# Reciprocal row sums of the feed-forward attention spread over rows by bf16 products of 48 rows

## The diff under test

In the feed-forward layers, 16 fp32 products per tile (64 columns of weights, made from one column of `rinv` repeated, against the fp32 identity) give way to eight bf16 products against a constant. GpSimd splits `rinv` into three bf16 parts whose sum is exact, in four operations. One product with the bf16 identity turns the parts to 48 rows by 128 queries, ScalarE copies them to SBUF as bf16, and each of the eight products picks with a 0/1 matrix of 48 by 128 the three parts of two heads. The turning takes the slot that `spread` had; `spread` moves one frame later, `project` stays. The constants add 1024 bf16 columns to the `masks` input. The planner of the shared banks gets new figures, so banks can be given out otherwise.

```diff
+B_SPREAD = B_BASE + E
+PARTS = 3
+B_END = B_SPREAD + QB * P
...
+    side = key // DH
+    for n in range(QB):
+        head = 8 * (n // 4) + 4 * (n % 4 // 2) + 2 * side + n % 2
+        masks += [((query < PARTS * H) & (query % H == head)).astype(f32)]
...
-               turn_p0=(0.65, 1.5), turn_p1=(0.65, 4.0), spread=(0.7, 2.0), project=(2.0, 1.0), turn_h=(0.4, 2.0),
+               turn_r=(0.15, 0.8), turn_p0=(0.65, 1.5), turn_p1=(0.65, 4.0), spread=(0.4, 2.0), project=(2.0, 1.0), turn_h=(0.4, 2.0),
...
+            if ffn:
+                steps[4 * lt + 6].append((0, "turn_r", lt))
             for half in range(self.halves):
-                steps[4 * lt + (6 if ffn else 7)].append((0, "spread", self.halves * lt + half))
+                steps[4 * lt + 7].append((0, "spread", self.halves * lt + half))
...
+                    if kind == "turn_r":
+                        pe.wait_ge(*S.at("split_step", 4 * tile + 4))
+                        last = pe.matmul(misc[0:PARTS * H, 0:P],
+                                         rinv_parts[:, lt % 2, :, :].rearrange("p a h -> p (a h)"),
+                                         mk[:, B_ID:B_ID + P], start=True, stop=True)
+                    elif kind == "spread":
+                        pe.wait_ge(*S.at("rT_ready" if L.ffn else "rinv_ready", tile + 1))
                         if L.ffn:
                             for n in range(4):
-                                for side in range(2):
-                                    h = 8 * half + 4 * (n // 2) + 2 * side + n % 2
-                                    last = pe.matmul(misc[DH * side:DH * side + DH, n * P:(n + 1) * P],
-                                                     rinv[:, lt % 2, h:h + 1].broadcast_to([P, DH]), ident,
-                                                     start=True, stop=True)
+                                at = B_SPREAD + (4 * half + n) * P
+                                last = pe.matmul(misc[:, n * P:(n + 1) * P], mk[0:PARTS * H, at:at + P],
+                                                 rinvT[:, lt % 2, :], start=True, stop=True)
...
+                    if kind == "turn_r":
+                        act.wait_ge(*S.at("misc_full", use + 1))
+                        act.activation(rinvT[:, lt % 2, :], misc[0:PARTS * H, 0:P], ACT.Copy).then_inc(S["rT_ready"], 1)
...
+                def split_inverse(k, lt):
+                    tile = 4 * k + lt
+                    step = 4 * tile
+                    whole, parts = rinv[:, lt % 2, :], rinv_parts[:, lt % 2, :, :]
+                    pool.wait_ge(*S.at("rinv_ready", tile + 1))
+                    pool.tensor_copy(parts[:, 0, :], whole).then_inc(S["split_step"], 1)
+                    pool.wait_ge(*S.at("split_step", step + 1))
+                    pool.tensor_tensor(rinv_rest[:, :], whole, parts[:, 0, :], ALU.subtract).then_inc(S["split_step"], 1)
+                    pool.wait_ge(*S.at("split_step", step + 2))
+                    pool.tensor_copy(parts[:, 1, :], rinv_rest[:, :]).then_inc(S["split_step"], 1)
+                    pool.wait_ge(*S.at("split_step", step + 3))
+                    pool.tensor_tensor(parts[:, 2, :], rinv_rest[:, :], parts[:, 1, :], ALU.subtract)\
+                        .then_inc(S["split_step"], 1)
...
                         for b, par in norms_at(L, f, -3, 2):
                             root(b)
+                        if L.ffn:
+                            for kk, lt in at_slot(frame, (6, 10, 14, 18)):
+                                split_inverse(kk, lt)
```

More of the change, by code:

```diff
@@ L94 @@
 B_BASE = B_ONE + P
-B_END = B_BASE + E
+B_SPREAD = B_BASE + E
+PARTS = 3
+B_END = B_SPREAD + QB * P
 def shape_constants():
@@ L160 @@
     stats=(2, 2), moments=(2, 2), pow_ready=(2, 1), rstd=(1, 1), xn_ready=(2, 0), normed=(2, 2), xT_ready=(1, 1),
-    misc_full=(28, 11), rot_ready=(0, 4), sine_ready=(5, 0), cosine_ready=(5, 0), swapped0=(40, 0), swapped1=(40, 0), swapped2=(40, 0), swapped3=(40, 0),
+    misc_full=(30, 11), rot_ready=(0, 4), sine_ready=(5, 0), cosine_ready=(5, 0), swapped0=(40, 0), swapped1=(40, 0), swapped2=(40, 0), swapped3=(40, 0),
     q_ready=(4, 1), kT_ready=(0, 1), k_ready=(1, 4),
@@ L164 @@
     pT_full=(8, 8), pT_ready=(8, 8), pT1_ready=(4, 4), yraw_ready=(8, 2), y_full=(0, 2), sink_diff=(2, 2), sink_shift=(2, 2),
-    sink_exp=(2, 2), denom=(2, 2), inverse=(0, 2), rinv_ready=(2, 2), null_step=(0, 2), yT_ready=(4, 2), vz_zero=(0, 1),
+    sink_exp=(2, 2), denom=(2, 2), inverse=(0, 2), rinv_ready=(2, 2), split_step=(8, 0), rT_ready=(2, 0), null_step=(0, 2), yT_ready=(4, 2), vz_zero=(0, 1),
     base_ready=(1, 0), x1_ready=(2, 2), square_ready=(2, 0), rms_step=(2, 0), h2_ready=(2, 0), h2T_ready=(2, 0),
@@ L314, in freed_by @@
             return "null_ready", 2 * b + arg + 1
+        if kind == "turn_r":
+            return "rT_ready", 4 * k + arg + 1
         if kind == "spread":
@@ L390, in build @@
         rinv = sb("rinv", [P, 2, H])
+        rinv_parts = sb("rinv_parts", [P, 2, PARTS, H], BF16)
+        rinv_rest = sb("rinv_rest", [P, H])
+        rinvT = sb("rinvT", [PARTS * H, 2, P], BF16)
         rinv_wide = sb("rinv_wide", [P, 2, H, VD])
@@ L715, in tail_step @@
                     side_free(use)
-                    if kind == "spread":
-                        pe.wait_ge(*S.at("rinv_ready", tile + 1))
+                    if kind == "turn_r":
[5 more added lines that the diff above has]
+                        pe.wait_ge(*S.at("rT_ready" if L.ffn else "rinv_ready", tile + 1))
                         if L.ffn:
                             for n in range(4):
-                                for side in range(2):
-                                    h = 8 * half + 4 * (n // 2) + 2 * side + n % 2
-                                    last = pe.matmul(misc[DH * side:DH * side + DH, n * P:(n + 1) * P],
-                                                     rinv[:, lt % 2, h:h + 1].broadcast_to([P, DH]), ident,
-                                                     start=True, stop=True)
+                                at = B_SPREAD + (4 * half + n) * P
+                                last = pe.matmul(misc[:, n * P:(n + 1) * P], mk[0:PARTS * H, at:at + P],
+                                                 rinvT[:, lt % 2, :], start=True, stop=True)
                         else:
@@ L1394, in tail_step @@
                     tile = 4 * k + lt
-                    if kind == "project" and L.ffn:
+                    if kind == "turn_r":
+                        act.wait_ge(*S.at("misc_full", use + 1))
+                        act.activation(rinvT[:, lt % 2, :], misc[0:PARTS * H, 0:P], ACT.Copy).then_inc(S["rT_ready"], 1)
+                    elif kind == "project" and L.ffn:
                         act.wait_ge(*S.at("x1_ready", tile + 1))
```

## What the kernel has to compute

```python
logits = jnp.einsum('bhqd,bhkd->bhqk', q, k) / math.sqrt(DH)
logits = jnp.where(mask, -jnp.inf, logits)
lse = jax.nn.logsumexp(logits, axis=-1, keepdims=True)
denom_log = jnp.logaddexp(lse, attn_sink.reshape(1, H, 1, 1))
attn = jnp.exp(logits - denom_log)
y = jnp.einsum('bhqk,bhkd->bhqd', attn, v)
y = y.transpose(0, 2, 1, 3).reshape(Bx, Tx, H * DH)
x = x + (y @ proj_w + proj_b)
```

## The kernel as it stood

| | us |
|---|---|
| median of 3 runs | 1302.37 |
| lowest and highest run | 1300.74, 1305.19 |
| span of the profiled execution | 1292.3 |
| TensorE busy in the span | 1021.6 (79%) |
| VectorE busy | 824.0 (64%) |
| GpSimd busy | 602.6 (47%) |
| ScalarE busy | 559.6 (43%) |
| TensorE in the chain that ended last | 57% of the span |

### Profiler output for the unedited kernel

One profiled execution on the slowest core, in us unless ns is written; L12 is line 12 of the kernel. 1 busy time (PEld: TensorE's weight loads), 2 busy tenths in 40 slices (PEclk: granted clock), 3 DMA queues, 4 the chain that ended last, 5 costly groups with the idle time before them and its releaser, 6 DMA issues.

```text
span 1292.3 us, 25355 instructions
## 1 busy us (share of the span) xinstructions
PE 1021.6 (79%) x7834; PEld 731.3 (57%) x7834; DVE 824.0 (64%) x2020; ACT 559.6 (43%) x2140; POOL 602.6 (47%) x762
## 2 busy tenths in 40 slices
PE   2799999998638773499999986999999988288760
PEld 1577666676426662355555654666676666266550
DVE  4788888886414341377777766888988875234334
ACT  0455565556312220155555551655555665132210
POOL 1434555553426777332333303245655553437772
PEclk9899999999959997599999997999999999689995
DMA  8122222110023330100000001122331110133324
GB/s 255 50 91 76 87 86 80 56 59 19 20 53 97 101 95 12 52 31 17 18 17 1 2 2 65 54 76 90 105 104 50 48 36 18 35 85 96 93 59 162
DMA packets 86239, 82.53 MB, mean 64 GB/s; under 512 B 15951, under 2 KB 66792, under 8 KB 86112
## 3 DMA queue, kind: packets, MB, share of 16 engines
q1 hardware_dynamic: 69376, 60.61, 15.4%
q0 software_dynamic: 10240, 17.35, 4.0%
q10 hardware_dynamic: 6496, 2.95, 0.9%
HBM read 39.22 MB, written 24.91 MB: 50 GB/s over the span
## 4 chain that ended last, share of the span: by engine, by line
PE 57%; DVE 12%; issue 9%; SPq 6%; POOL 6%; DMA 5%; ACT 3%; POOLq 2%; DVEq 0%; ACTq 0%
PE ps L813 10%; PE ps L768 7%; PE ps L830 7%; PE ps L700 6%; PE ps L795 6%; PE ps L734 4%; SPq L654 3%; PE ps L722 3%; SPq L648 3%; POOL answers L1623 3%; PE ps L760 3%; ACT prob L1359 2%; PE ps L841 2%; DVE shift L1080 2%; PE ps L907 2%
## 5 line engine op out<-in xcount | busy, mean ns | idle before, releaser
L1359 ACT ACTIVATE prob<-ps,shift 128x128 f32<-128x128 f32 (+1 forms) x768 | 311.8, 421 | 116.6 <-DVE shift L1080 115.5
L1623 POOL DMA_INDIRECT answers<-yraw,qT x192 | 187.8, 978 | 111.4 <-DVE yraw L1295 59.5
L1080 DVE TENSOR_REDUCE shift<-ps 128x4 f32<-128x512 f32 (+1 forms) x192 | 182.6, 951 | 50.5 <-PE ps L768 24.1
L813 PE MATMUL ps<-tb,prob 128*128 128x128 f32 x1152 | 169.5, 283 | 0.1
L1085 DVE COPY pT<-ps 128x512 f32<-128x512 f32 x192 | 131.7, 686 | 46.2 <-PE ps L813 46.0
L1359 ACT ACTIVATION_READ_ACCUMULATOR prob<-ps,shift 128x1 f32 x768 | 158.5, 206 | 0.0
L813 PEld LDWEIGHTS ps<-tb,prob 128*128 128x128 f32 x1152 | 122.1, 141 | 63.6 <-issue 59.8
L1573 POOL DMA_INDIRECT routed<-row_out,row_at x128 | 129.1, 1009 | 24.3 <-issue 21.1
L830 PE MATMUL ps<-pT,v 128*64 128x256 f32 x768 | 111.1, 395 | 11.5 <-issue 8.8
L768 PE MATMUL ps<-keyT,qT 64*128 64x256 f32 (+1 forms) x1024 | 119.4, 352 | 0.0
L1386 ACT ACTIVATE yraw<-ps 128x256 f32<-128x256 f32 x128 | 49.1, 383 | 151.4 <-PE ps L830 151.4
(11 more groups left out here) (155 smaller groups left out, 1774.2 us busy)
## 6 DMA issues: line engine op xcount, KB each, us to landing
swapped<-rot_b SPq DMA_DIRECT2D x160, 128.0 KB, 2.1
qT<-routed SPq DMA_DIRECT2D x192, 68.0 KB
shared<-in_w_up SPq DMA_DIRECT2D x32, 256.0 KB
shared<-in_w_down SPq DMA_DIRECT2D x32, 128.0 KB
swapped<-answers SPq DMA_DIRECT2D x8, 512.0 KB, 3.6
shared<-answers SPq DMA_DIRECT2D x8, 512.0 KB, 6.8
answers<-yraw,qT POOLq DMA_INDIRECT x192, 2.2
routed<-nothing ACTq DMA_DIRECT2D x1, 2244.0 KB, 10.3
```

The source lines that it names most:

```text
L813: last = pe.transpose(ps[:, BANK_SIDE + bank, h * P:(h + 1) * P], prob[:, s % 4, h, c * P:(c + 1) * P], ident)
L1080: dve.tensor_reduce(shift[:, lt % 2, 4 * g:4 * g + 4], score_view(L, s, lt), AX.X, ALU.max, negate=True)\
L1359: last = act.activation(prob[:, s % 4, h, 0:keys(lt)], score_view(L, s, lt)[:, h, :], ACT.Exp, bias=shift[:, lt % 2, one:one + 1], accum_o ...
L1623: pool.indirect_dma_start(answers, bass.IndirectOffsetOnAxis(rows_in[:, g % XSLOTS, b, R_ID:R_ID + 1].bitcast(U32), 0), ey[:, g % YSLOTS, ...
```

## Forecast, written ahead of the run

It took the feed-forward attention as bound mostly by TensorE. From 1302 us it took off 16 us for the tiles and added 3 us for layer ends and masks: about 1289 us, range 1274 to 1307 us.

## Timing with the edit

Slower: a run takes 0.8% more time than it did.

The changed kernel is slower: 1312.62 us median of 4 runs (1308.09 to 1315.25) against 1301.55 us (1299.96 to 1305.19) of the kernel before beside it, a ratio of 1.008, 95% interval 1.0052 to 1.0108.

The account below looks back on a forecast made before the run.

Parts of the forecast that it names:

- The price of the new products: Feed-forward attention, TensorE: eight bf16 products at 0.06 us each, 0.1 us for turning; saves 1.3 us a tile, 42 in all.
- GpSimd's split: Between reciprocal and TensorE: four GpSimd operations, 1.0 to 1.2 us, behind a DMA issue; TensorE waits up to 1.7 us.
- 0.1 us gained in one kind of frame, 0.9 us in the other, 16 us: Gain 0.1 us where VectorE and ScalarE set the pace, 0.9 us in the other; 16 tiles each, 16 us.
- The last tile of each layer about 1 us: At the end of each layer the last tile has a longer path, about 1 us each.
- Slower only if the parts come late in every frame: Parts late in every frame, TensorE stands 1.7 us each time: 1318 us; slower by over 0.3% had chance 0.16.
- The cost of the larger masks at the start: At the start of the kernel 256 KB more of masks are loaded, about 1 us.

## Afterwards

### Why the prediction was wrong

The change was forecast at 1289 us (1274 to 1307) and measured at 1312.62 us. TensorE did get less work; the step from that work to the time failed.

For what follows: the kernel goes in frames, one per unit of attention, and 16 units of two sequences, four tiles, make a round. The feed-forward attentions are the first and the third. The spread is the step that brings the reciprocals into the layout of the result, the turning step is the new product that turns the bf16 parts together with ScalarE's copy of it, and a planner gives four shared PSUM banks to such steps by estimated hold times. Cheap products are the eight bf16 ones per tile.

- **The price of the new products: somewhat low.** It was put at 0.6 us a tile with the turning product, a gain of 1.3 us a tile and 42 us in all. They are busy 0.97 us a tile, of which the turning product has 0.24 us in place of 0.1. TensorE's busy time for this step fell from 64.7 to 31.1 us, by 34 us or 1.05 us a tile.
- **GpSimd's split: its length right, its role wrong.** The four operations take 1.05 us in a row, as estimated from one 0.25 us operation. But they were thought to hold TensorE by up to 1.7 us, counting on a GpSimd that was then in a DMA issue. In the profile after it was waiting for the reciprocals, and the parts of every tile were ready at least 0.7 us before TensorE came to them. With one GpSimd operation in place of four the kernel took 1309.8 us, ratio 1.0078 against 1.0080.
- **"0.1 us gained in one kind of frame, 0.9 us in the other, 16 us": this step failed.** (For the second kind its own terms, 1.3 us less a wait of 0.2 us, give 1.1.) It priced the saving as if the spread stayed where it was, and gave no price to three things that the diff does: the turning product takes a PSUM bank until ScalarE comes to copy it, the spread goes into the frame of the gate step (the product that picks experts), and it comes right ahead of the projection. Eight cheap products on constant data, in the new place and without the turning step, did gain: 1296.3 us, ratio 0.9952. With split, turning product and copy run but not used, the same kernel took 1310.2 us, ratio 1.0072. **The turning step is the main cause of the loss: about 1.2%, 16 us, more than the cheap products bring in their new place (0.5%, 6 us).**
- **How it costs.** ScalarE takes instructions in order, and has the exponentials of its frame ahead of the copy of the turned parts. The bank was read up to 1.7 us after the turning product ended where the planner had 0.8 us, so the next products that were given this bank waited for it: 7.7 us ahead of the rope projections (queries and keys), 5.8 us ahead of turn_x (the product that turns the next inputs), 2.8 us ahead of place (the one that ranks the tokens of an expert). In the profiles the step adds 12 us to the first three of the four rounds of both attentions together (417.0 us without it, 429.2 us with it run but not used). A planner figure of 2.0 us in place of 0.8 takes 8 us off them (428.2 to 419.9 us), and 6 us off the median (1306.5 us).
- **The 16 us turn up in a run, by luck.** Over those same rounds the cheap products without the turning step gained 16 us on the kernel before (433.3 to 417.0 us), but in the later place. In the old place, where the forecast counted them, they lost 11 us there (443.9 us): TensorE then stood in waits that the fp32 products had filled, and its granted clock fell, to a mean of 0.93 from 60 to 296 us where it was 1.00. That kernel took 1313.4 us.
- **"The last tile of each layer about 1 us": far too small, and the second cause.** No row stood behind this figure. From the 48th of 64 units to the first expert product the changed kernel took 8.7 us longer than before in the first attention (108.1 against 99.4 us) and 5.3 us longer in the third. There the projection is the first product of its frame and waits for the result of the spread, yT, up to 2.7 us each (13.7 us in all, none before). The granted clock of these stretches is 0.92 and 0.93 in place of 0.97, and where it falls to 0.66 a projection takes 3.49 us in place of 1.95. This belongs to the later place of the spread: without the turning step the wait for yT is as long (14.1 us) and the two ends are 10 us longer than before, with fp32 products they are 18 us longer, and with cheap products in the old place 4 us. With the spread ahead of the gate in its frame the wait for yT halves (6.6 us), the ends are 11 us longer and not 14, and the kernel took 1306.7 us. With this and the planner's figure it took 1302.3 us, level with the kernel before (ratio 0.9997 to 1.0038).
- **"Slower only if the parts come late in every frame":** the other side came, by another road. The forecast looked for what TensorE would wait for, and not for what would wait for the new step's bank.
- **The cost of the larger masks at the start** was put at 1 us, also without a row. The first maximum of the scores started 1.05 us later (43.41 against 42.36 us), but with the spread moved and the old masks it started at 43.21 us, so no cost of the masks is shown.

A tempting account falls short as well. The move of the spread by one frame, alone and with fp32 products, takes 1310.3 us, ratio 1.0065, and so seems to explain the whole loss. But cheap products gain 17 us by the same move (1313.4 us in the old place, 1296.3 us in the new): it costs them at the ends of the layers, too, and gives back more in the rounds.

What stays open: of the 16 us of the turning step the profiles show 12 in the rounds. Whether it costs anything at the ends of the layers they do not show. The two ends together are 6 us longer with the step unused than without it. But it is 7.6 us more in the first attention, at a granted clock of 0.87 against 0.93, and 1.3 us less in the third, at 0.93 against 0.90: the difference goes with the clock of one execution. The 6 us of the planner's figure and the 6 us of the spread ahead of the gate are each at the edge of the noise; only both together (10 us) are clear of it. The runs on constant data send other tokens to the experts; the comparison that prices the turning step is between two runs with the same constant.

### What to carry to other kernels

Before trusting a saving on the busiest engine, look at what the change puts in the queues of the others: a small product whose result a busy engine must read in order holds its PSUM bank until that engine comes round, and unrelated work pays for it. Where banks are planned from estimated hold times, measure the hold of each new step and put it in; one number was worth about 6 us here. Look at the end of a pipeline apart from its steady part: here the rounds won 5 us and the two ends lost 14. And work on TensorE in a frame that others pace may be filling a wait: taking it away can cost more than it saves. Here the granted clock fell and 13 us were lost with the cheap products in the old place.

### What the runs showed of the hardware

Less work made TensorE slower. In the run whose spread was eight cheap bf16 products on a constant, in the frame of the old fp32 ones, it was busy 2.12 of 4.00 us, with waits of 1.25 and 1.72 us, and then ran at a granted clock of 0.50, the 1.2 GHz level, for the next 6 us, where the same scores took 2.08 us in place of 1.13. In the kernel before, with waits of 0.63 and 1.02 us in such a frame, it stayed at 1.00. The Trainium skill says in TensorE: Matmul & The Clock Gate, section "What's actually happening", that "the default state is throttled, and activity releases the throttle"; the trace agrees, as the clock fell where there was less activity, to 0.50.

Eight bf16 products of 48 rows and 128 columns, each with weights of its own, took 0.62 us from the first start to the last end at a granted clock of 1.00. One takes 0.216 us, so by this estimate they follow each other at (0.62 - 0.216) / 7 = 0.058 us. The same page of the Trainium skill, in "Wait — 56ns, not 53.3ns?", has 55.6 ns for 128 columns at the higher clock; the trace agrees within 3 ns, loads of weights included.
